# The second attention's units by token tile, the first stage's tail reordered, and the feed-forward scales sent ahead of a head's sums, in a two-layer language-model tower

## The chip, the cores and the metric

The kernel runs on the 8 cores of one Trainium2 chip. The batch has 4 sequences of 512 tokens; two cores share a sequence. Both compute what all its tokens need (first layer, keys and values of the second), and each finishes 256 of its rows. Cores exchange nothing. The metric is the device time of the slowest core in microseconds (us).

The engines: TensorE (PE in the profile; PEld is its weight load) multiplies matrices into PSUM, which has eight banks of 512 fp32 columns; VectorE (DVE), ScalarE (ACT) and GpSimd (POOL) work on elements, GpSimd in SBUF only; SyncE (SP) issues nearly all DMAs, in the order of its program. Each engine runs its own list in order and waits for semaphores.

## The reference

```
h = ts_w[buckets(x)] + pos_w[relative position]            # (4, 512, 512)
h = h + mla(layernorm(h))      # 16 heads, causal; low-rank q and kv, rotary part of 64, kv of 128
h = h + ffn(layernorm(h))      # int8 fake-quantised: scale = max|row| / 127 for x, w_gate_up, hidden, w_down
                               # silu(gate) * up, inner width 1408
h = h + attn1(layernorm(h))    # 16 query heads of 32, 8 key/value heads, rotary
h = h + ffn1(layernorm(h))     # ternary weights (c_fc, c_proj) scaled by mean|w|; relu^2 rounded to 255 steps
```

In `attn1` the sequence has four blocks of 128 and up to 8 are selected, so all are kept, and its mask ends as -10000 above the diagonal. The kernel stores tokens and some dimensions reversed; nothing below depends on that.

## The kernel before, in words

Five stages, `e`, `a`, `f`, `b` and `g`, with a barrier between two. For each stage and engine there is one function (`e_pe`, `a_dve`, ...) which lists that engine's work by hand. Semaphores carry the dependences. There is no planner: the order on each engine is the order of the source.

**Stage e** (0 to 95 us) builds h from bucket masks, takes the layernorm, makes the low-rank query and key inputs ("latents") of the four token tiles n = 0 to 3, and folds the weights of each of 16 heads into two products (`weights(h)`: TensorE, L615 and L620; ScalarE copies them out, L382 and L384, the first of them for a DMA to a scratch in DRAM, L274). For a tile: `raw(n)` projects; `rope_key(n)` (VectorE, L534 to L539) rotates the shared key into KP; `turn(n)` (TensorE, L667 to L671) transposes key and latents, and waits for KP; `high(n)` (ScalarE, L414 to L419) writes their high parts, and `low(n)` (VectorE, L546 to L551) the rests. fp32 operands are split into two fp32r numbers in this way all through the first attention. The first stage also does two query halves in advance, j = 0 and 2: `rope(j)` (VectorE, L1036 to L1042, six instructions, ends in the sum QPF), `rope_high(j)` (ScalarE, L1055, two copies), `rope_low(j)` (VectorE, L1048). The tail of `e_dve` is rope(0), rope_low(0), rope(2), rope_key(3), rope_low(2), low(3); that of `e_act` has latents(3), rope_high(2), weights(13), high(3), weights(14, 15); that of `e_pe` has weights(12, 13), turn(3), weights(14, 15).

**Stage a** (95 to 324 us) runs 16 heads (h), each a round of scores, softmax, normalising on GpSimd (L1091), transposes, values and projection. Beside it go jobs for later layers. One is the fake quantisation of the feed-forward weights: heads 0 to 5 take row maxima in 30 pieces (`weight_peak`), head 6 makes scales and reciprocals (`weight_scales`, L845 to L850), and from head 7 on GpSimd multiplies 27 turned pieces, three a head, by the reciprocals (`weight_mul`, L866) and VectorE rounds them a head later (L871). The reciprocals lie by row on partitions and are wanted along the columns, on every partition: four DMAs write them to DRAM (`scale_scr`, L825 and L826, semaphore `fw_scr`), and one of 1664 KB reads them back into all partitions of SW (L829). The other job is the sum of |w| of the last layer's weights, in 32 loads of 256 KB through a ring of four slots of WVO: `sum_load` (SyncE, L799) waits for the slot's last user; `sum_act` (ScalarE, L805) sums, three a head from head 4 on. `weight_sync(h)` is SyncE's part of a head; in `a_sync` it comes behind the loads of the next head's attention weights (L278, L282). SyncE runs about a head ahead of the engines. On GpSimd a head is: normalise four tiles, `weights_low` (VOL; on GpSimd only for heads 0 to 6, on VectorE, L1071, from 7 on), three `weight_mul`, `split_weights(h + 2)`, `split_rope_weights`.

**Stage f** (324 to 390 us) is the first feed-forward layer, with the keys and values of the second attention.

**Stage b** (390 to 486 us) is the second attention for the core's two token tiles t. Query products of tile t land in PSUM bank 1 + t. VectorE rotates (`rotate`, `query_sum`), ScalarE writes high parts (L1969), VectorE the rests (`low(t, g)`, L1900, g a half of the heads), TensorE turns four stacks at a time (chunk c; L2041, banks 5 to 7), ScalarE copies them to QT1 (L1976, `b_stacked`). Then 16 units m, each two query heads of one tile: `scores(m)` (TensorE, L2070, two banks of 0 to 3); `top(m)` (VectorE, L1930); `exps(m)` (ScalarE, L2002); `turn(m)` (TensorE, L2082, banks 4 and 5), copied out by VectorE (L1949) and ScalarE (L2010); `values(m)` (TensorE, L2094, banks 6 and 7); `norm_out(m)` (VectorE, L1938 and L1941). In TensorE's loop turn runs 2 steps behind scores and values 3; norm_out is 4 behind in VectorE's. Unit m is head pair hp and tile t by `hp, t = divmod(m, QT)`, QT = 2, so the two tiles alternate. Each step also carries one piece of the last layer's weights through a ring of three slots of GW: load (SyncE), `piece_round` (GpSimd, L957), `piece_cut(m)` (VectorE, L963, in step m), `piece_out(m - 1)` (ScalarE, L973, in step m), which frees the slot. There are 16 pieces.

**Stage g** is the last feed-forward layer for the 256 rows. The diff doesn't touch it.

## Time and profile before

| | us |
|---|---|
| runs of the kernel | 523.12, 525.69, 527.31; median 525.69 |
| the profiled execution's own time | 524.13 |
| its span, first to last instruction, on the slowest core (core 2) | 522.3 |
| spans of the eight cores | 508.1 to 522.3 |
| busy on core 2: PE, PEld, DVE, ACT, POOL | 461.2, 337.4, 367.7, 257.0, 194.7 |
| stages e, a, f, b, g on core 2, rounded | 95, 229, 66, 96, 36 |

The profile is of one execution, on its slowest core. Times in the views are us from the first instruction. The granted clock is the share of TensorE's full clock that the chip's throttle let through; it takes two levels, 1.00 (2.4 GHz) and 0.50 (1.2 GHz), and a stretch that has both shows a mean. The views used are the page's 40 slices, the spans of the cores, the chain of waits (followed back from the last instruction), the timeline of one engine, the DMA issues with their time to landing, and the busy time by window.

### The profile page before, as it was taken

Reading aid. Unit: us, or ns where it says so; the run is one execution under the profiler, and the core shown is the slowest. Engines: PE = TensorE matmul, PEld = TensorE weight load, DVE = VectorE, ACT = ScalarE, POOL = GpSimd, SP = SyncE. Lnnn points to the kernel's source line nnn. Section 1 sums busy time; section 2 is a strip of 40 time slices with the busy share of each in tenths; the row PEclk is TensorE's granted clock in tenths of the full one; section 3 lists DMA queues with packets and bytes.
Section 4 is the critical chain, followed back from the end, with each engine's and each line's share of the span. In section 5 each row is a group of like instructions: output and inputs, shape, how many; then the busy total and the mean of one; then the engine's idle time right before and its main releaser. Section 6 shows DMA issues by size and latency. Waiting matters only on the chain.

```text
span 522.3 us, 7909 instructions; the slowest of 8 cores (508.1 to 522.3 us)
## 1 busy us (share of the span) xinstructions
PE 461.2 (88%) x2740; PEld 337.4 (65%) x2740; DVE 367.7 (70%) x787; ACT 257.0 (49%) x582; POOL 194.7 (37%) x252
## 2 busy tenths in 40 slices
PE   2899998779999999799989998698889699999896
PEld 1345565568787778688777787354445489998473
DVE  4996438488888877878888766987857575783354
ACT  2354356343444565455555664343334784684153
POOL 0012133043434323677776665854434022230111
PEclk9999999999999999889999999999999685798999
DMA  7972664443446659145554332760000044240001
GB/s 182 282 220 46 193 196 121 126 128 115 114 115 183 179 100 276 61 147 159 159 158 136 122 110 94 246 214 0 0 1 1 1 159 124 82 161 2 0 1 40
DMA packets 36406, 62.10 MB, mean 119 GB/s; under 512 B 3984, under 2 KB 17296, under 8 KB 36112
## 3 DMA queue, kind: packets, MB, share of 16 engines
q1 hardware_dynamic: 36224, 61.35, 40.1%
q10 hardware_dynamic: 144, 0.26, 0.4%
q8 instruction: 22, 0.36, 0.3%
q14 instruction: 16, 0.13, 0.1%
HBM read 57.90 MB, written 3.70 MB: 118 GB/s over the span
## 4 chain that ended last, share of the span: by engine, by line
PE 44%; DVE 29%; ACT 9%; DMA 6%; issue 5%; POOL 5%; PEldq 2%; POOLq 1%; SPq 0%; ACTq 0%; PEld 0%; DVEq 0%
PE PS L1024 5%; PE PS L1026 5%; DVE QPF L1039 5%; PE PS L1025 5%; PE PS L2094 4%; PE PS L630 3%; PE PS L2082 2%; PE PS L656 2%; PE PS L1561 2%; DVE QPS L1048 2%; DMA SW<-scale_scr 2%; DVE NMX L1119 2%; PEldq L154 2%; DVE QPF L1042 2%; PE PS L620 2%
## 5 line engine op out<-in xcount | busy, mean ns | idle before, releaser
L1091 POOL TENSOR_SCALAR PR<-PR,RSUM 128x128 f32<-128x128 f32 (+1 forms) x64 | 35.1, 556 | 100.4 <-DVE RSUM L1125 100.2
L1209 ACT ACTIVATE PR<-PS,NMX 128x128 f32<-128x128 f32 (+1 forms) x64 | 33.5, 526 | 49.6 <-DVE NMX L1119 49.2
L866 POOL TENSOR_TENSOR FW<-FW,SW 128x704 f32<-128x704 f32 (+1 forms) x27 | 44.7, 1681 | 5.4 <-DMA SW<-scale_scr 5.4
L957 POOL TENSOR_SCALAR GW<-GW,WSC 128x1024 f32<-128x1024 f32 x16 | 18.8, 1174 | 58.0 <-DMA GW<-in_c_fc 30.4
L2094 PEld LDWEIGHTS PS<-VB,PT 128*128 128x128 f32 x256 | 35.6, 222 | 1.3 <-issue 1.2
L1198 ACT ACTIVATE PTH<-PS 128x256 fp32r<-128x256 f32 (+2 forms) x48 | 23.5, 491 | 25.9 <-PE PS L1295 25.8
L2094 PE MATMUL PS<-VB,PT 128*128 128x33 f32 x256 | 35.5, 299 | 0.8 <-DVE RS L1941 0.8
L1024 PE MATMUL PS<-OPS,QNH 128*128 128x128 f32 (+1 forms) x64 | 25.2, 393 | 11.5 <-ACT PR L1209 9.9
L1133 DVE TENSOR_TENSOR PTL<-PS,PTH 128x256 fp32r<-128x256 f32 (+2 forms) x48 | 26.6, 553 | 6.6 <-ACT PTH L1198 6.2
L1119 DVE TENSOR_REDUCE NMX<-PS 128x1 f32<-128x128 f32 (+1 forms) x64 | 29.3, 479 | 0.7 <-PE PS L1283 0.6
L1930 DVE TENSOR_REDUCE NM<-PS 128x2 f32<-128x1024 f32 x16 | 19.5, 1222 | 12.6 <-PE PS L2070 12.5
L1039 DVE TENSOR_TENSOR QPF<-PS,TRIG 32x256 f32<-32x256 f32 x64 | 26.9, 421 | 2.0
L1024 PE MATMUL PS<-VOH,OTH 128*128 128x512 f32 x64 | 26.0, 406 | 2.0 <-DVE OTL L1141 2.0
L805 ACT ACTIVATE WVO<-WVO 128x512 f32<-128x512 f32 x32 | 20.0, 627 | 12.8 <-DMA WVO<-in_c_projT 7.9
L615 PE MATMUL PS<-WKV,WQN 128*128 128x128 f32 x96 | 15.6, 304 | 11.7 <-DMA WOT<-in_woT 10.1
L630 PE MATMUL PS<-MSK,TAB 128*32 128x512 bf16 x384 | 23.6, 382 | 2.5 <-DVE MSK L498 2.5
L1295 PE MATMUL PS<-CST,PR 128*128 128x128 f32 x144 | 24.0, 275 | 1.9 <-DVE PTL L1133 1.9
L1125 DVE RECIPROCAL RSUM<-SUM 128x1 f32<-128x1 f32 x64 | 9.1, 158 | 23.2 <-ACT PR L1209 23.1
L1026 PE MATMUL PS<-VOH,OTL 128*128 128x512 f32 x64 | 25.3, 395 | 0.0
L1025 PE MATMUL PS<-VOL,OTH 128*128 128x512 f32 x64 | 25.3, 395 | 0.0
L1024 PE MATMUL PS<-PTH,OPS 128*128 128x256 f32 (+1 forms) x66 | 21.6, 328 | 3.3 <-DVE PTL L1133 3.3
L615 PEld LDWEIGHTS PS<-WKV,WQN 128*128 128x128 f32 x96 | 13.5, 211 | 15.7 <-DMA WOT<-in_woT 10.1
(252 smaller groups left out, 1392.3 us busy)
## 6 DMA issues: line engine op xcount, KB each, us to landing
FW<-in_w_gate_up SPq DMA_DIRECT2D x22, 256.0 KB, 2.9
FW<-in_w1T SPq DMA_DIRECT2D x16, 352.0 KB, 3.1
WOT<-in_woT SPq DMA_DIRECT2D x16, 256.0 KB, 5.0
WVO<-in_c_fc SPq DMA_DIRECT2D x16, 256.0 KB, 5.4
WVO<-in_c_projT SPq DMA_DIRECT2D x16, 256.0 KB, 3.9
GW<-in_c_fc SPq DMA_DIRECT2D x8, 512.0 KB, 4.3
GW<-in_c_projT SPq DMA_DIRECT2D x8, 512.0 KB, 3.6
SW<-scale_scr SPq DMA_DIRECT2D x2, 1664.0 KB, 8.6
```

The source lines that it names most:

```text
L615: mm = eng.matmul(PS[:, QK_BANK, k * P:(k + 1) * P], WQN[:, u, k * P:(k + 1) * P], WKV[:, u, 0, :], start=True, stop=True)
L630: mm = eng.matmul(PS[32 * r:32 * r + 32, n % 2, :], TAB[:, part, q, :], MSK[:, q, r * S:(r + 1) * S], start=(q == 0 and part == 0), stop=( ...
L866: eng.tensor_tensor(w, w, piece_rows(i)[0], ALU.mult).then_inc(fw_mul, 1)
L1024: eng.matmul(out, lhs[0], rhs[0], start=start, stop=False, skip_group_check=skip)
L1025: eng.matmul(out, lhs[0], rhs[1], start=False, stop=False, skip_group_check=skip)
L1026: return eng.matmul(out, lhs[1], rhs[0], start=False, stop=stop, skip_group_check=skip)
L1039: eng.tensor_tensor(QPF[other:other + ROPE // 2, :], rope_psum(j)[r:r + ROPE // 2, :], TRIG[r:r + ROPE // 2, 1, q], ALU.mult).then_inc(qp_ ...
L1091: eng.tensor_scalar(PR[:, i, 0:(i + 1) * P], PR[:, i, 0:(i + 1) * P], RSUM[:, u, i:i + 1], 1.0, ALU.mult, ALU.mult).then_inc(pn_ready, 1)
L1119: eng.tensor_reduce(NMX[:, u, i:i + 1], PS[:, bank, col:col + (i + 1) * P], AX, ALU.max, negate=True)\
L1133: eng.tensor_tensor(PTL[:, 0:i + 1, i * P:(i + 1) * P], PS[:, PTB, col:col + (i + 1) * P].rearrange("p (k q) -> p k q", q=P), PTH[:, 0:i + ...
L1209: eng.activation(PR[:, i, 0:(i + 1) * P], PS[:, bank, col:col + (i + 1) * P], ACT.Exp, bias=NMX[:, u, i:i + 1], accum_out=SUM[:, u, i:i + ...
L2094: mm = eng.matmul(PS[:, 6 + m % 2, r * (HD + 1):(r + 1) * (HD + 1)], PT1[:, m % 3, r, c * P:(c + 1) * P], VB[:, c, hp, :], start=(c == 0), ...
```

## The change

Three edits.

First stage: VectorE's tail becomes rope(0), rope_low(0), rope_key(3), rope(2), low(3), rope_low(2); in ScalarE's, rope_high(2) goes behind high(3).

First attention: in `weight_sync` of head 8 the read of the reciprocals into SW, with its wait for the four writes, goes ahead of the three sum loads.

Second attention: the units go through all eight head pairs of tile 0, then those of tile 1. The second tile's four chunks of stacks are turned inside the unit loop, two behind scores(1) and two behind turn(0), into banks 6 and 7; ScalarE copies them in its steps 0 and 1, behind the exponentials; VectorE makes the last rests behind the first maximum. Cuts and outs of the weight pieces come one step later. The waits of the loop are changed to match.

```
--- before.py
+++ after.py
@@ -452,9 +452,9 @@
             squares(3)
             weights(12)
             latents(3)
-            rope_high(eng, 2)
             weights(13)
             high(3)
+            rope_high(eng, 2)
             weights(14, 15)
 
         def e_dve(eng):
@@ -598,10 +598,10 @@
             eng.wait_ge(trig_loaded, 16)
             rope(eng, 0)
             rope_low(eng, 0)
+            rope_key(3)
             rope(eng, 2)
-            rope_key(3)
+            low(3)
             rope_low(eng, 2)
-            low(3)
 
         def e_pe(eng):
             def weights(*heads):
@@ -814,6 +814,9 @@
 
             for i in head_pieces(h):
                 ring_load(eng, i)
+            if h == SCALE_AT + 2:
+                eng.wait_ge(fw_scr, 64)
+                eng.dma_start(SW[:, :], scale_scr[1:2].to_broadcast([P, ROWS1 + ROWS2])).then_inc(fw_rows, 16)
             for i in head_sums(h - 1):
                 sum_load(eng, i)
             scr = [scale_scr[r:r + 1, c0:c1].rearrange("o (p t) -> (o p) t", p=P)
@@ -824,9 +827,6 @@
                 for r in range(2):
                     eng.dma_start(scr[2 * r], FSC[:, r, 0:T1]).then_inc(fw_scr, 16)
                     eng.dma_start(scr[2 * r + 1], FSC[:, r, T1:]).then_inc(fw_scr, 16)
-            if h == SCALE_AT + 2:
-                eng.wait_ge(fw_scr, 64)
-                eng.dma_start(SW[:, :], scale_scr[1:2].to_broadcast([P, ROWS1 + ROWS2])).then_inc(fw_rows, 16)
             if h == NH:
 
                 eng.wait_ge(fw_mul, TURNED)
@@ -1858,6 +1858,10 @@
         OUT_BANK = (7, 4)
         QCHUNKS = NH // 4
 
+        def stack_bank(i):
+
+            return 5 + i % 3 if i < QCHUNKS else 6 + i % 2
+
         def b_sync(eng):
             for i in range(GRING, PIECES):
                 piece_load(eng, i)
@@ -1920,7 +1924,6 @@
             rotate(1)
             query_sum(1)
             low(1, 0)
-            low(1, 1)
 
             def top(m):
 
@@ -1932,7 +1935,7 @@
 
             def norm_out(m):
 
-                hp, t = divmod(m, QT)
+                t, hp = divmod(m, NH // 2)
                 eng.wait_ge(b_values_ps, m + 1)
                 o = PS[:, 6 + m % 2, 0:2 * (HD + 1)].rearrange("p (r d) -> p r d", d=HD + 1)
                 eng.reciprocal(RS1[:, m % 2, :], o[:, :, HD]).then_inc(b_recip_ready, 1)
@@ -1951,10 +1954,12 @@
             for m in range(UN + LN):
                 if m < UN:
                     top(m)
+                if m == 0:
+                    low(1, 1)
                 if LT <= m < UN + LT:
                     turned(m - LT)
-                if m < PIECES:
-                    piece_cut(eng, m)
+                if 1 <= m <= PIECES:
+                    piece_cut(eng, m - 1)
                 if m >= LN:
                     norm_out(m - LN)
 
@@ -1974,7 +1979,7 @@
                     i = QCHUNKS * t + c
                     eng.wait_ge(b_stack_ps, i + 1)
                     eng.activation(QT1[:, 4 * c:4 * c + 4, t * P:(t + 1) * P],
-                                   PS[:, 5 + i % 3, :].rearrange("p (g q) -> p g q", q=P), ACT.Copy).then_inc(b_stacked, 1)
+                                   PS[:, stack_bank(i), :].rearrange("p (g q) -> p g q", q=P), ACT.Copy).then_inc(b_stacked, 1)
 
             key_inputs_act(eng, 3)
             eng.activation(HP, H[:, 0:QT, :], ACT.Copy, scale=CST[:, C_OWN:C_OWN + 1]).then_inc(own_rows_ready, 1)
@@ -1990,8 +1995,6 @@
             high(1, 0)
             stacks(0, 1)
             high(1, 1)
-            stacks(1, 0)
-            stacks(1, 1)
 
             def exps(m):
 
@@ -2014,8 +2017,11 @@
                     turned(m - LT)
                 if m < UN:
                     exps(m)
-                if 1 <= m <= PIECES:
-                    piece_out(eng, m - 1)
+                if m < 2:
+
+                    stacks(1, m)
+                if 2 <= m < PIECES + 2:
+                    piece_out(eng, m - 2)
 
             for t in range(QT):
                 eng.wait_ge(b_out_ps, t + 1)
@@ -2029,16 +2035,17 @@
             mm.then_inc(b_project_ps, 1)
 
         def b_pe(eng):
-            def stacks(t):
-
-                for c in range(QCHUNKS):
+            def stacks(t, g):
+
+                for c in range(QCHUNKS // 2 * g, QCHUNKS // 2 * (g + 1)):
                     i = QCHUNKS * t + c
                     if c % (QCHUNKS // 2) == 0:
                         eng.wait_ge(b_low, i // (QCHUNKS // 2) + 1)
                     if i >= 3:
-                        eng.wait_ge(b_stacked, i - 2)
+
+                        eng.wait_ge(b_stacked, i - 2 if i < QCHUNKS + 2 else i - 1)
                     for k in range(4):
-                        mm = eng.transpose(PS[:, 5 + i % 3, k * P:(k + 1) * P],
+                        mm = eng.transpose(PS[:, stack_bank(i), k * P:(k + 1) * P],
                                            STK[:, 4 * c + k, :, :].rearrange("p x d -> p (x d)").bitcast(F32), ident)
                     mm.then_inc(b_stack_ps, 1)
 
@@ -2051,21 +2058,22 @@
             query_products_pe(eng, 1)
 
             eng.wait_ge(k_stacked, 2 * NT)
-            stacks(0)
-            stacks(1)
-
-            eng.wait_ge(b_stacked, QT * QCHUNKS)
-            eng.wait_ge(k_stacked, 2 * NT)
+            stacks(0, 0)
+            stacks(0, 1)
+
             eng.wait_ge(k_rotations, 3 * NT)
             eng.wait_ge(k_values_ready, NT)
             eng.wait_ge(mean_ready, 1)
-            eng.wait_ge(b_rotations, 3 * QT)
 
             def scores(m):
 
-                hp, t = divmod(m, QT)
+                t, hp = divmod(m, NH // 2)
                 if m >= 2:
                     eng.wait_ge(b_exp_ready, 2 * m - 2)
+                else:
+
+                    eng.wait_ge(b_rotations, 3 * m + 3)
+                eng.wait_ge(b_stacked, QCHUNKS * t + hp // 2 + 1)
                 for r in range(2):
                     mm = eng.matmul(PS[:, 2 * (m % 2) + r, :], QT1[:, 2 * hp + r, t * P:(t + 1) * P],
                                     KT1[:, hp, :], start=True, stop=True)
@@ -2077,6 +2085,9 @@
                 if m >= 1:
                     eng.wait_ge(b_turned0, m)
                     eng.wait_ge(b_turned1, m)
+                else:
+
+                    eng.wait_ge(b_stacked, QCHUNKS)
                 for r in range(2):
                     for c in range(TT):
                         mm = eng.transpose(PS[:, 4 + r, c * P:(c + 1) * P], PE1[:, m % 3, r, c * P:(c + 1) * P], ident)
@@ -2084,11 +2095,13 @@
 
             def values(m):
 
-                hp, t = divmod(m, QT)
+                t, hp = divmod(m, NH // 2)
                 eng.wait_ge(b_turned0, m + 1)
                 eng.wait_ge(b_turned1, m + 1)
                 if m >= 2:
                     eng.wait_ge(b_out_ready, m - 1)
+                else:
+                    eng.wait_ge(b_stacked, QT * QCHUNKS)
                 for r in range(2):
                     for c in range(TT):
                         mm = eng.matmul(PS[:, 6 + m % 2, r * (HD + 1):(r + 1) * (HD + 1)],
@@ -2101,11 +2114,13 @@
                     scores(m)
                 if LT <= m < UN + LT:
                     turn(m - LT)
+                if 1 <= m <= 2:
+                    stacks(1, m - 1)
                 if m >= LV:
                     values(m - LV)
             for t in range(QT):
 
-                eng.wait_ge(b_out_ready, UN - 1 + t)
+                eng.wait_ge(b_out_ready, NH // 2 * (t + 1))
                 for k in range(KT):
                     mm = eng.transpose(PS[:, 4 + t, k * P:(k + 1) * P], AO[:, t, k * P:(k + 1) * P], ident)
                 mm.then_inc(b_out_ps, 1)
```

## Rows read from the trace of the kernel before

In a timeline a line is: start us, us, engine, line, operation, out<-in, shapes, xcount [idle before <-releaser]. SPq is SyncE issuing DMAs. A line of the chain of waits is start, us, what. A line of the DMA issues ends in KB each and median us from issue to landing. A line by window is: window, length, then busy us (and count) of PE, PEld, DVE, ACT and POOL, the granted clock, the share of the DMA engines, and GB/s.

**Rows 1.** Timeline 78 to 104 us of TensorE (PE), then of ScalarE (ACT)
```profile
84.87 1.04 PE L620 MATMUL PS<-WOT,WKV 128*128 128x512 f32 x2
...
88.22 0.33 PE L667 MATMUL PS<-CST,KP 128*128 128x128 f32 x1 [2.32 <-DVE KP L539]
...
90.07 1.92 PE L620 MATMUL PS<-WOT,WKV 128*128 128x512 f32 x2
...
86.53 0.85 ACT L1055 ACTIVATE QPS<-QPF 64x256 fp32r<-64x256 f32 x2 [1.00 <-DVE QPF L1042]
...
93.92 0.69 ACT L384 ACTIVATE WVO<-PS,SML 128x512 f32<-128x512 f32 x1 [0.55 <-PE PS L620]
```

**Rows 2.** SyncE's queue by timeline, chain of waits, DMA issues, 180 to 225 us
```profile
189.77 0.43 SPq L826 DMA_DIRECT2D scale_scr<-FSC  x1
...
192.73 8.44 SPq L799 DMA_DIRECT2D WVO<-in_c_fc  x3
...
201.22 10.69 DMA SW<-scale_scr
...
scale_scr<-FSC SPq DMA_DIRECT2D x2, 2.0 KB, 4.5
```

**Rows 3.** Timeline 183 to 252 us of GpSimd (POOL), then of VectorE (DVE)
```profile
202.31 1.60 POOL L1091 TENSOR_SCALAR PR<-PR,RSUM 128x128 f32<-128x128 f32 x3 [3.46 <-DVE RSUM L1125]
...
212.05 5.36 POOL L866 TENSOR_TENSOR FW<-FW,SW 128x704 f32<-128x704 f32 x3 [5.41 <-DMA SW<-scale_scr]
...
219.24 1.40 POOL L1091 TENSOR_SCALAR PR<-PR,RSUM 128x128 f32<-128x128 f32 x3
...
234.83 1.41 POOL L1091 TENSOR_SCALAR PR<-PR,RSUM 128x128 f32<-128x128 f32 x3 [2.46 <-DVE RSUM L1125]
...
249.26 1.42 POOL L1091 TENSOR_SCALAR PR<-PR,RSUM 128x128 f32<-128x128 f32 x3 [2.46 <-DVE RSUM L1125]
...
213.06 2.82 DVE L1048 TENSOR_TENSOR QPS<-QPF,QPS 64x256 fp32r<-64x256 f32 x2 [0.20 <-ACT QPS L1055]
```

**Rows 4.** Timeline 400 to 450 us, TensorE (PE)
```profile
404.25 1.95 PE L2041 MATMUL PS<-CST,STK 128*128 128x128 f32 x16
...
407.97 1.09 PE L2041 MATMUL PS<-CST,STK 128*128 128x128 f32 x8 [1.78 <-DVE STK L1900]
...
411.93 2.07 PE L2070 MATMUL PS<-KT,QT 128*128 128x512 f32 x4 [0.69 <-ACT QT L1976]
...
416.79 1.91 PE L2082 MATMUL PS<-CST,PE 128*128 128x128 f32 x8
...
422.33 0.70 PE L2070 MATMUL PS<-KT,QT 128*128 128x512 f32 x2
...
422.87 1.03 PE L2082 MATMUL PS<-CST,PE 128*128 128x128 f32 x8
...
427.96 1.94 PE L2094 MATMUL PS<-VB,PT 128*128 128x33 f32 x16 [0.62 <-DVE RS L1941]
...
432.07 3.46 PE L2094 MATMUL PS<-VB,PT 128*128 128x33 f32 x16
```

**Rows 5.** Timeline 400 to 450 us of ScalarE (ACT), then of VectorE (DVE)
```profile
408.05 0.63 ACT L1969 ACTIVATE STK<-RS 128x512 fp32r<-128x512 f32 x1
...
411.90 1.28 ACT L2002 ACT_TABLE_LOAD   x1
...
414.45 1.27 ACT L2002 ACTIVATE PE<-PS,NM 128x512 f32<-128x512 f32 x2 [1.27 <-DVE NM L1930]
...
417.34 1.05 ACT L973 ACTIVATE CFQ<-GW 128x1024 fp32r<-128x1024 f32 x1
...
413.19 1.22 DVE L1930 TENSOR_REDUCE NM<-PS 128x2 f32<-128x1024 f32 x1 [3.78 <-PE PS L2070]
...
423.75 0.69 DVE L963 TENSOR_SCALAR GW<-GW 128x1024 f32<-128x1024 f32 x1 [1.99 <-POOL GW L957]
```

**Rows 6.** Busy time by window, second attention, core 2
```profile
436.00:440.00 4.00, 4.00 (x20) 3.80 (x19) 2.82 (x5) 1.72 (x4) 1.46 (x2) 0.50 0.42 131
```

More of the change, by code:

```diff
@@ L600, in e_dve @@
             rope_low(eng, 0)
+            rope_key(3)
             rope(eng, 2)
-            rope_key(3)
+            low(3)
             rope_low(eng, 2)
-            low(3)
         def e_pe(eng):
@@ L1859, in tower_kernel, with stack_bank @@
         QCHUNKS = NH // 4
+        def stack_bank(i):
+            return 5 + i % 3 if i < QCHUNKS else 6 + i % 2
         def b_sync(eng):
@@ L1922, in b_dve @@
             low(1, 0)
-            low(1, 1)
             def top(m):
@@ L1953, in b_dve @@
                     top(m)
+                if m == 0:
+                    low(1, 1)
                 if LT <= m < UN + LT:
                     turned(m - LT)
-                if m < PIECES:
-                    piece_cut(eng, m)
+                if 1 <= m <= PIECES:
+                    piece_cut(eng, m - 1)
                 if m >= LN:
@@ L1992, in b_act @@
             high(1, 1)
-            stacks(1, 0)
-            stacks(1, 1)
             def exps(m):
@@ L2016, in b_act @@
                     exps(m)
-                if 1 <= m <= PIECES:
-                    piece_out(eng, m - 1)
+                if m < 2:
+                    stacks(1, m)
+                if 2 <= m < PIECES + 2:
+                    piece_out(eng, m - 2)
             for t in range(QT):
@@ L2031, in b_pe, with stacks @@
         def b_pe(eng):
-            def stacks(t):
-                for c in range(QCHUNKS):
+            def stacks(t, g):
+                for c in range(QCHUNKS // 2 * g, QCHUNKS // 2 * (g + 1)):
                     i = QCHUNKS * t + c
@@ L2053, in b_pe @@
             eng.wait_ge(k_stacked, 2 * NT)
-            stacks(0)
-            stacks(1)
-            eng.wait_ge(b_stacked, QT * QCHUNKS)
-            eng.wait_ge(k_stacked, 2 * NT)
+            stacks(0, 0)
+            stacks(0, 1)
             eng.wait_ge(k_rotations, 3 * NT)
@@ L2103, in b_pe @@
                     turn(m - LT)
+                if 1 <= m <= 2:
+                    stacks(1, m - 1)
                 if m >= LV:
```

30 lines of the change are left out of this document (18 added, 12 removed).

## The prediction

> **What bounds the kernel now.** I read the page's slices first, then the spans of the cores, the chain of waits, and then each place that the diff touches by the timeline of each engine. TensorE is busy nearly everywhere, so the question at each place is whether it stands still, or runs slowly, for want of something that the change brings earlier. Three places answer.
>
> The end of the first stage. TensorE finishes head 13's folded weights at 85.9 us (84.87 + 1.04) and stands 2.32 us until the turn of token tile 3, which waits for the tile's rotated key; VectorE makes that behind a whole query rotation [rows 1]. After the pause the same two products of a head take 1.92 us instead of 1.04. The stage ends with ScalarE's last copy at 94.61 us; the barrier follows at once.
>
> Head 7 of the first attention. SyncE issued the last write of the feed-forward scales at 189.77; it landed 4.5 us later, near 194.7. The read that spreads them over SW went out only at 201.22, because SyncE was held in three loads of sums from 192.73 to 201.17 (the last waits for ScalarE to free its slot), and took 10.69 us [rows 2]. GpSimd stood 5.41 us for it. Heads start 16.93 and then 15.59 us apart around that place (202.31, 219.24, 234.83), against 14.43 for the next (249.26) [rows 3].
>
> The start of the second attention. TensorE turns the second token tile's stacks at 407.97 (after 1.78 us of waiting) and later, and only when all eight are copied come the first scores, 411.93, though the first tile's stacks were turned by 406.20 [rows 4]. VectorE then stood 3.78 us before its first maximum, and waited 1.99 us at piece 3 of the last layer's weights [rows 5]. Core 2, the slowest, ran part of this stage at a granted clock of 0.50, the 1.2 GHz level [rows 6].
>
> **Part 1, the first stage's tail.** VectorE now makes the key's rotation right behind the first query half's low parts, at 83.5, so the key is ready about 85 and the turn is set by TensorE itself: 85.9 instead of 88.22, 2.3 us earlier. The rotation of query half 2 comes later by what the key's takes, up to 1.7 us (88.22 - 86.53: from that half's sum to the turn). Its sum let ScalarE start the high part at 86.53, so now near 88.2 [rows 1]; ScalarE does that copy after tile 3's own high parts, which end near 88.3, so this isn't late. But the copy's 0.85 us now stands ahead of the copies of heads 14 and 15. From the turn to the stage's end took 6.39 us (94.61 - 88.22). Add 0.85; take off the 0.88 of slow matmuls if the pause that preceded them is gone: 6.4, end at 92.3, a gain of 2.3. If they stay slow it is 1.4. VectorE's low parts of tile 3 and of half 2 come behind, and end by about 90, under head 15's products. I take 2.3, ends 1.4 and 2.4. No DMA is moved here; the stores follow ScalarE's copies.
>
> **Part 2, the scales ahead of the sums.** SyncE now waits at 192.7 for the four writes (194.7), issues the read there, 6.5 us earlier, and then the three sum loads. What queues behind the new wait is the first of them (2 us late, and ScalarE first wants it in the next head, ten microseconds on); the last was waiting until 201 anyway. The next head's weights go out as before. With 10.69 us of flight the scales land by 205.4; GpSimd reaches its first product at 206.64 (212.05 - 5.41) [rows 3]. Its pause goes whole, with 1.2 us to spare. Flight beside three weight pieces issued just before may be longer, flight without the last of the sum loads shorter; I keep the same time.
>
> GpSimd's 5.41 us are not the gain, as TensorE was partly busy meanwhile. The gain is read from head starts: two periods of 16.93 + 15.59 = 32.52 become two of 14.43, 28.86, so 3.7 us. The regular head holds everything that head 7 will hold (three products on GpSimd right behind the last normalising), and so their effect on VectorE. Ends: 2.5, if the second period stays long, and 5.4, if the whole pause comes out. I take 3.7.
>
> The row beside this: VectorE's two QPS subtractions took 2.82 us at 213.06, while GpSimd was in its products (212.05 to 217.41) [rows 3]. The Trainium skill (SBUF — State Buffer, section "SBUF: two separate sides") says that a VectorE instruction with two SBUF inputs and a GpSimd one exclude each other for a whole instruction. That speaks against the move: the products now meet VectorE's subtraction of VOL instead. By the rule at its worst the time would be 521.5, by the regular head's row 516.7.
>
> **Part 3, the second attention.** With durations of [rows 4, 5]: scores of units 0 and 1 go at 406.2, 0.70 us each, done by 407.6 (unit 1 needs the second tile rotated, which it is before its stacks are built). TensorE then turns two of the second tile's stacks at 407.97, done 409.1. VectorE's first maximum runs 407.9 to 409.1, low part to 409.8, second maximum to 411.0. ScalarE loads its table (1.28) after its last high part (408.05 + 0.63), to 410.0, exponentials of unit 0 (1.27) to 411.3, two stack copies (1.1, an estimate from those exponentials of the same tiles) to 412.3, exponentials of unit 1 to 413.5, two more copies to 414.5, its turned half to 415.0, unit 2's exponentials to 416.2, then piece 0 out (1.05) by 417.2. TensorE: scores 2 at 411.3, turn 0 to 413.0, the last two stacks to 414.0, scores 3 to 414.7, turn 1 (after ScalarE) 415.0 to 416.0, values of unit 0 from 416.0.
>
> New waits: the last stacks stand between turn 0 and scores 3 and wait for ScalarE's copies; ScalarE's copies stand ahead of its turned half. Both are in the times above. No matmul is added: sixteen units and eight chunks of stacks as before.
>
> Is that gain kept? Piece 0's slot is free at 417.2 instead of 418.39 (417.34 + 1.05). Piece 3 could be cut 5.36 us after that (423.75 - 418.39: load and rounding), so at 422.6 now, but it is wanted one unit later than before. Unit 0's output and then the values of unit 2 follow it: 423.7, where they were at 427.96 [rows 4]. Gain 4.2. If the clock is low over the front, its matmuls cost about twice (scores 2.07 for four instead of 0.70 for two, a turn 1.91 instead of 1.03): values of unit 0 at 419.0, piece 0 out at 419.3, values of unit 2 near 425.8, gain 2.2. If the ring of three slots paces all units, the gain is the shift of piece 0 (-0.9) and one unit less behind the last cut, about 2.7: 1.8. Between these, 1.8 and 4.2, I take 3.0. Ordering by token tile saves nothing at the end: both output turns still come behind the last unit's values.
>
> **The sum.** 2.3 + 3.7 + 3.0 = 9.0 us. The stages between are chains that start at a barrier and so move whole. Against the profiled execution: 524.13 (a span of 522.3 and 1.8 around it) gives 515.1. That execution is 1.6 below the median of the three, 525.69; from the median it is 516.7. The ends: 1.4 + 2.5 + 1.8 = 5.7, 520.0; 2.4 + 5.4 + 4.2 = 12.0, 513.7. A measurement of this kernel can tell about 1% (5.3 us) from no change.
>
> **The rivals.** (a) The sum holds near its middle: 516.7, chance 0.62.
>
> (b) The small ends: clock low at the front, ring as pacemaker, second head period still long: 520.0. For it: 0.50 in rows 6 and VectorE's 1.99 at the ring. Against: two of three places have a plain pause in front of a waiting TensorE. 0.19.
>
> (c) GpSimd's products block VectorE: each is 5.36 / 3 = 1.79 us [rows 3]; if three of VectorE's instructions with two SBUF inputs wait for a whole one each in head 7, and the regular period holds one such wait already, head 7 lasts 14.43 + 3.6 = 18.0, 1.1 more than its 16.93. With the second period as it is, part 2 gives -1.1 instead of 3.7, and the time is 521.5. Against: the regular head meets the same and takes 14.43. 0.04.
>
> (d) The clock falls for longer: in the second attention at 0.50, values of a unit take 3.46, a turn 1.91, scores 1.2, against 1.9, 1.03 and 0.70: 2.9 us more for each unit [rows 4, 6]. Place: units 3 to 10, after the pause at 409.1 to 411.3 and the ring's wait. It ends slower than before from four more slow units on the slowest core (11.6 - 9.0 = 2.6): 528.3. For it: rows 6. Against: the new order has fewer pauses there, not more. 0.03. The Trainium skill (TensorE: Matmul & The Clock Gate, "HAM oscillation — how this bites in real kernels") says that such pauses return the array to its lower clock and that the work behind them pays; by it the front would be at the lower level, part 3 would give 2.2, and the sum would be 517.5.
>
> (e) The low clock goes on the slowest core, with the pauses: three slow units fewer, 8.7 more: 508.0. 0.09.
>
> (f) The scales still land late, or the change does nothing at head 7 because the writes land late: part 2 gives 1, 519.4. 0.03.
>
> **How the numbers follow.** Predicted 516.7. The range: (a), (b) in part, (e) in part: 511.0 to 521.0. Faster by over 1% (under 520.4): (a) 0.62, (e) 0.09, (f) 0.03, and half of (b), 0.09, less 0.02 for (a)'s edge: 0.81. Within 1%: the rest of (b), (c) and the edge: 0.16. Slower: 0.03.
>
> **What would show it.** Right: no wait of TensorE's key turn on KP, stage end near 92.3; the SW read issued near 194.7, GpSimd's first product near 206.6, head 8 starting 14.4 us behind head 7; the first scores about 0.2 us behind the first tile's stacks, the values of unit 2 some 19.5 us after the first stack turn (23.7 before). Wrong: a later first exponential than 411 on the old scale, SW landing after 206.6, a granted clock of 0.50 for more than four units on the slowest core, or the last cut waiting on the ring for each third unit longer than now.

## The result, and the profile after

The changed kernel takes 517.63 us (median of 20 runs) against 524.65 for the kernel before (20 runs beside them): ratio 0.9885, 95% interval 0.9849 to 0.992, so 4.2 to 7.9 us less. Executed once more beside other kernels (`after_more`) it gave 0.9827 (0.9774 to 0.988). The profiled execution took 516.13 (524.13 before), with a span of 514.3 on its slowest core, now core 6 (522.3, core 2). The mean span of the eight cores went from 515.1 to 507.9.

Core against core is no fair comparison of a stage here, as each meets the low clock elsewhere. I therefore read each milestone on all eight cores and took means. Ratios and their intervals count only executions in which neither die ran long at a lower granted clock than the other; the profiled ones of `p2`, `p3_more` and `sw_input` have two to four such cores, and of `p2` nothing behind the first attention is compared.

| mean of 8 cores, us | before | after | forecast of the difference |
|---|---|---|---|
| end of the first stage | 93.5 | 91.6 | -2.3 |
| head 7 to head 10 starting | 47.4 | 45.5 | -3.7 |
| first stack turn to the values of unit 2 | 23.5 | 19.8 | -4.2 |
| first stack turn to the output turns | 68.4 | 63.4 | -3.0 |

The three stretches (the last row holds the one above it) gained 1.9 + 1.9 + 5.0 = 8.8 us, but the mean span only 7.1: the rest of the kernel took 1.7 us longer, where the forecast had the stages between "move whole".

First stage, timeline of TensorE and then of ScalarE, kernel after, core 6. Against [rows 1]: the key's turn (L667) waits for nothing, and the two products behind it keep the full clock.

```profile
84.89 1.05 PE L620 MATMUL PS<-WOT,WKV 128*128 128x512 f32 x2
85.78 0.27 PE L667 MATMUL PS<-CST,KP 128*128 128x128 f32 x1
...
89.44 0.91 PE L615 MATMUL PS<-WKV,WQN 128*128 128x128 f32 x6 [1.42 <-ACT WQKE L382]
90.18 1.02 PE L620 MATMUL PS<-WOT,WKV 128*128 128x512 f32 x2
...
87.92 0.86 ACT L1055 ACTIVATE QPS<-QPF 64x256 fp32r<-64x256 f32 x2
88.80 0.49 ACT L382 ACTIVATE WQKE<-PS 128x384 f32<-128x384 f32 x1
...
91.24 0.69 ACT L384 ACTIVATE WVO<-PS,SML 128x512 f32<-128x512 f32 x1 [0.37 <-PE PS L620]
```

The copy of 0.86 that now stands ahead of ScalarE's copies of head 14 is on the path: TensorE waits 1.42 us behind it (L382). From the turn to the end it is 6.15 us (91.93 - 85.78), where the forecast had 6.4.

The scales, timeline of SyncE's queue and of GpSimd, kernel after, core 6. Against [rows 2, 3]: the read goes out before the sums, 7.06 us earlier by this core's clock than before on core 2, and yet GpSimd waits for it.

```profile
191.39 2.73 SPq L770 DMA_DIRECT2D FW<-in_w1T  x3
194.16 0.67 SPq L819 DMA_DIRECT2D SW<-scale_scr  x1
194.93 6.41 SPq L799 DMA_DIRECT2D WVO<-in_c_fc  x3
...
202.49 1.59 POOL L1091 TENSOR_SCALAR PR<-PR,RSUM 128x128 f32<-128x128 f32 x3 [3.46 <-DVE RSUM L1125]
...
207.75 5.46 POOL L866 TENSOR_TENSOR FW<-FW,SW 128x704 f32<-128x704 f32 x3 [0.94 <-DMA SW<-scale_scr]
...
217.42 1.41 POOL L1091 TENSOR_SCALAR PR<-PR,RSUM 128x128 f32<-128x128 f32 x3 [2.46 <-DVE RSUM L1125]
...
232.79 1.41 POOL L1091 TENSOR_SCALAR PR<-PR,RSUM 128x128 f32<-128x128 f32 x3 [1.02 <-DVE RSUM L1125]
```

The transfers of the tile SW, same kernel and core (the second read, much later, took 6.7):

```profile
DMA to landing us min/median/max: 6.7/10.1/13.5
```

The read's flight is 13.5 us here and 13.5 to 17.8 on the eight cores (mean 15.3); before it was 8.9 to 12.0 (10.8). Flight is counted from the start of the issuing instruction; that one took 0.3 to 3.1 us itself (mean 1.4), before 0.4. GpSimd still waits 0.9 to 4.6 us (mean 2.8, before 5.6). The sum loads, now behind the read, land late too: from head 7's start to head 10's ScalarE waits 7.5 us for them in the mean of the cores, before 3.2. On core 0:

```profile
207.73 0.64 ACT L805 ACTIVATE WVO<-WVO 128x512 f32<-128x512 f32 x1 [1.56 <-DMA WVO<-in_c_fc]
...
223.83 0.63 ACT L805 ACTIVATE WVO<-WVO 128x512 f32<-128x512 f32 x1 [2.27 <-DMA WVO<-in_c_fc]
```

The second attention, timelines of TensorE, ScalarE and VectorE, kernel after, core 6, against [rows 4, 5]:

```profile
405.74 1.95 PE L2048 MATMUL PS<-CST,STK 128*128 128x128 f32 x16
407.44 1.18 PE L2078 MATMUL PS<-KT,QT 128*128 128x512 f32 x4
409.47 1.09 PE L2048 MATMUL PS<-CST,STK 128*128 128x128 f32 x8 [0.85 <-DVE STK L1904]
412.81 0.73 PE L2078 MATMUL PS<-KT,QT 128*128 128x512 f32 x2 [2.25 <-ACT PE L2005]
...
418.54 1.87 PE L2107 MATMUL PS<-VB,PT 128*128 128x33 f32 x16
...
425.84 1.94 PE L2107 MATMUL PS<-VB,PT 128*128 128x33 f32 x16 [0.89 <-DVE RS L1944]
...
411.50 1.26 ACT L2005 ACTIVATE PE<-PS,NM 128x512 f32<-128x512 f32 x2
...
418.52 1.07 ACT L973 ACTIVATE CFQ<-GW 128x1024 fp32r<-128x1024 f32 x1
...
424.67 0.69 DVE L963 TENSOR_SCALAR GW<-GW 128x1024 f32<-128x1024 f32 x1 [1.85 <-POOL GW L957]
```

The first scores come 1.70 us behind the first stack turn (7.68 before on core 2), the first exponential at 5.76 (10.20), the values of unit 2 at 20.1 (23.7). The cut of piece 3 still waits 1.85 us for the ring, and TensorE stands 0.89 behind it. From the first stack turn to the values of unit 2 the granted clock was 0.78 or 0.79 on six of the eight cores before (0.93 on two); now it is 1.00 on four and 0.91 or 0.92 on four. Busy time by window, same core (columns as in the front matter), against [rows 6]: low clock in parts, no stretch of it for long.

```profile
404.00:426.00 22.00, 17.59 (x115) 14.46 (x113) 15.56 (x23) 18.04 (x30) 1.12 (x1) 0.92 0.15 49
426.00:452.00 26.00, 26.00 (x201) 24.58 (x201) 20.99 (x38) 20.89 (x31) 8.95 (x8) 0.93 0.46 145
```

### The profile page after: what moved, and what is told of

It reads as the page before. It is cut to its first block, busy times and chain, and to the rows that moved or that the text cites. A ratio compares the mean times of both kernels' runs of the same rounds, so it can differ in the third digit from the quotient of the medians.

```text
span 514.3 us, 7924 instructions; the slowest of 8 cores (502.6 to 514.3 us)
## 1 busy us (share of the span) xinstructions
PE 452.4 (88%) x2740; PEld 329.1 (64%) x2740; DVE 364.2 (71%) x787; ACT 256.1 (50%) x582; POOL 194.3 (38%) x252
## 4 chain that ended last, share of the span: by engine, by line
PE 37%; DVE 30%; ACT 11%; DMA 9%; issue 5%; POOL 4%; PEldq 2%; SPq 1%; POOLq 1%; ACTq 0%; PEld 0%; DVEq 0%
PE PS L1024 5%; PE PS L1026 4%; PE PS L1025 4%; DVE QPF L1039 3%; PE PS L656 3%; PE PS L1561 3%; DVE NMX L1119 3%; DVE QPS L1048 2%; DMA GW<-in_c_projT 2%; ACT PR L1209 2%; PE PS L630 2%; DMA WVO<-in_c_fc 2%; DVE MSK L498 2%; PE PS L2107 2%; DVE OTL L1141 2%
## 5 line engine op out<-in xcount | busy, mean ns | idle before, releaser
L1209 ACT ACTIVATE PR<-PS,NMX 128x128 f32<-128x128 f32 (+1 forms) x64 | 33.4, 525 | 48.4 <-DVE NMX L1119 48.2
L1198 ACT ACTIVATE PTH<-PS 128x256 fp32r<-128x256 f32 (+2 forms) x48 | 23.4, 488 | 23.2 <-PE PS L1295 23.1
L2107 PE MATMUL PS<-VB,PT 128*128 128x33 f32 x256 | 32.4, 284 | 2.6 <-DVE RS L1944 2.5
L2107 PEld LDWEIGHTS PS<-VB,PT 128*128 128x128 f32 x256 | 31.8, 203 | 3.8 <-issue 3.7
L805 ACT ACTIVATE WVO<-WVO 128x512 f32<-128x512 f32 x32 | 20.0, 627 | 20.2 <-DMA WVO<-in_c_fc 10.9
L630 PE MATMUL PS<-MSK,TAB 128*32 128x512 bf16 x384 | 25.4, 405 | 2.5 <-DVE MSK L498 2.5
L1024 PE MATMUL PS<-VOH,OTH 128*128 128x512 f32 x64 | 25.8, 403 | 2.0 <-DVE OTL L1141 2.0
L838 DVE TENSOR_REDUCE FAM<-FW 128x1 f32<-128x512 f32 (+1 forms) x30 | 21.9, 730 | 2.5 <-DMA FW<-in_w_gate_up 1.9
L1024 PE MATMUL PS<-OPS,WH 128*128 128x512 f32 x48 | 21.0, 438 | 2.1 <-DVE OTL L1141 1.9
```

What stands on the lines that cost most here:

```text
L630: mm = eng.matmul(PS[32 * r:32 * r + 32, n % 2, :], TAB[:, part, q, :], MSK[:, q, r * S:(r + 1) * S], start=(q == 0 and part == 0), stop=( ...
L1024: eng.matmul(out, lhs[0], rhs[0], start=start, stop=False, skip_group_check=skip)
L1209: eng.activation(PR[:, i, 0:(i + 1) * P], PS[:, bank, col:col + (i + 1) * P], ACT.Exp, bias=NMX[:, u, i:i + 1], accum_out=SUM[:, u, i:i + ...
L2107: mm = eng.matmul(PS[:, 6 + m % 2, r * (HD + 1):(r + 1) * (HD + 1)], PT1[:, m % 3, r, c * P:(c + 1) * P], VB[:, c, hp, :], start=(c == 0), ...
```

## The experiments

Ratios are to the kernel before, run beside them. "Unit 2" is the time from the first stack turn to the values of unit 2, "out" that to the output turns, both means of eight cores.

**Each part alone.** `p1`: only the new order in `e_act` and `e_dve`. `p2`: only the moved read. `p3`: only the diff from `stack_bank` on, the shift of the pieces included.

> Only part 1, the first stage's tail. If the three parts add up as separate chains: the stage's last copy 1.9 us earlier in the mean of the eight cores (93.5 to 91.6 in the profiles of before and of the whole change), the time 1.5 to 2.3 lower, about 522.7 against 524.65. If the gain is given back at the next stage's start (its first normalising came 9.7 us behind the stage's end with the whole change, 9.35 before), the time is 0 to 1.5 lower. Heads 7 to 10 and the second attention as before.

> Only part 2, the scales' read ahead of head 8's three sum loads. Theory: the read is issued 7 us earlier but flies 13.5 to 18 us instead of 9 to 12, as it queues behind three weight pieces, so GpSimd still waits 1 to 4.6 us; head 7's start to head 10's takes 45.5 in the mean of the cores (47.4 before), the time 1.5 to 2.5 lower. Rival (the prediction's): 10.7 us of flight, no wait, 43.6 us, 3.7 lower.

> Only part 3, the second attention. Theory: the values of unit 2 come 19.8 us after the first stacks (23.5 before, mean of the cores), and the output turns 63 to 64 (68.4 before), the rest of the gain being fewer slow-clock units; the time 3.5 to 5.5 lower, about 520. If the slow units only fell by chance in the profile: 3 to 3.7 lower.

| | ratio (95%) | read from the profile |
|---|---|---|
| p1 | 0.9955 (0.9897 to 1.0013) | first stage ends at 91.3 |
| p2 | 1.0018 (0.9937 to 1.0099) | flight 12.4 to 17.4 us; head 7 to 10 45.1 |
| p3 | none, too few executions | unit 2 at 20.1, out at 62.3 |

Only the profiles place the parts: in time parts 1 and 2 are each too small for their few executions. Part 3 was executed again:

> Part 3 alone, once more with more rounds, since the first time gave no ratio. Theory: values of unit 2 near 20.1 us after the first stack turn and the output turns near 62 to 64 us after it (23.5 and 68.4 before), ratio to the kernel before 0.990 to 0.995. Rival (the low granted clock comes and goes by chance and makes up the difference between 3.4 and 6 us): output turns at 66 us or more behind the first stack turn, ratio 0.995 or above.

It gave 0.9908 (0.9855 to 0.9961), unit 2 at 20.2 and out at 62.9. It is the largest part, worth 2 to 8 us.

`p1` also measures chance: its second attention is that of the kernel before, yet it has unit 2 at 22.7 and out at 65.4 (23.5 and 68.4 before). So of the 5.0 us at the output turns up to 3 can be the draw of the one execution before; with `p1` as base the change gains 2.9 at unit 2 and 2.0 at the output turns.

**The read ahead of the weights too** (`sw_first`), all else as in the change:

```diff
+            if h == SCALE_AT + 2:
+                eng.wait_ge(fw_scr, 64)
+                eng.dma_start(SW[:, :], ...)
             for i in head_pieces(h):
                 ring_load(eng, i)
-            if h == SCALE_AT + 2:
...
```

> The whole change, with the scales' read also ahead of head 8's three weight pieces (1056 KB). Theory, the read queues behind those pieces: its flight falls by 3 us or more, to 10 to 13, GpSimd's wait before its first product is under 1 us on most cores, head 7 to head 8 takes 14.4 to 14.8, head 7 to 10 about 44; the time 1 to 2 below the whole change's. Rival, the flight is the read's own (1664 KB of scratch just written): still 13.5 to 18, the wait 1 to 4.6, no change of time. Rival 2, the pieces now come late instead: GpSimd waits for FW and not for SW.

SyncE's queue by timeline, and the waits of GpSimd from 196 to 250 us (what waited for what: us in all, times, longest), core 6:

```profile
193.78 0.32 SPq L817 DMA_DIRECT2D SW<-scale_scr  x1
194.15 1.61 SPq L770 DMA_DIRECT2D FW<-in_w1T  x3
195.86 4.06 SPq L799 DMA_DIRECT2D WVO<-in_c_fc  x3
```

```profile
POOL PR L1091 <- DVE RSUM L1125: 18.9, 8, 3.5
POOL FW L866 <- DMA FW<-in_w1T: 1.1, 2, 0.9
```

The read went out at about the same time, but flew 9.5 to 16.0 us (mean 11.9, against 15.3 behind the three pieces of 352 KB), and GpSimd waits for it on no core. Before its first product it now waits for a weight piece instead, 0.6 to 1.6 us on five of the cores: that is rival 2, in small. Head 10 starts 44.2 us behind head 7 (45.5 with the change). Ratio 0.9862 (0.9798 to 0.9926); from the change itself the time doesn't tell it apart, the profile does.

**No waiting for the read at all** (`sw_input`; it leaves out that the first scaling of the weights uses their reciprocals):

```diff
+            if h == SCALE_AT:
+                eng.dma_start(SW[:, :], <rows of w1T>).then_inc(fw_rows, 16)
-            if h == SCALE_AT + 2:
-                eng.wait_ge(fw_scr, 64)
-                eng.dma_start(SW[:, :], scale_scr[1:2]...)
```

> The whole change, but SW is filled at head 6 from rows of an input instead of from the scales at head 8; it leaves out that the first scaling of the feed-forward weights uses the reciprocals. Nothing waits for that read any more. Theory (the flight of the late read is what kept part 2 below its forecast): GpSimd has no wait for SW in head 7, its first product comes 4.5 to 5 us after the start of head 7 (7.09 in the mean of the cores with the change), head 8 starts 14.4 us after head 7 (15.40) and head 10 starts 43.6 to 44.2 us after head 7 (45.54): 1.3 to 1.9 us less. Rival (GpSimd's products hold VectorE up, whenever the scales land): head 10 stays at 45 us or more behind head 7 although GpSimd no longer waits. Time 1 to 2 us below the whole change.

Both halves told something. Heads 7 to 10 take 43.9 us (43.7 without the two cores that ran them at a clock of 0.81), only 0.2 less than with `sw_first`: that is about the floor, and GpSimd's products don't hold VectorE up for more when the scales are early. But the kernel is slower than before where it should have been faster, 1.005 (0.9997 to 1.0102), and the loss lies ahead of head 7: heads 0 to 7 take 106.5 us, 98.5 with the change, and the whole difference lies in heads 4 and 5 (7.0 and 1.2). The read stood at 163.77 ahead of loads that VectorE wanted (timeline of VectorE, core 6):

```profile
178.40 0.89 DVE L837 TENSOR_REDUCE FAM<-FW 128x1 f32<-128x704 f32 x1 [6.93 <-DMA FW<-in_w_down]
```

So the large read delays whatever is issued behind it; in SyncE's part for head 8 that is the sum loads, which have more slack, and in that for head 6 it is a load without any.

**Is it the order of the units, or the shift of the pieces?** `pieces_old` (and the same again as `old_piece2`) is the change with the pieces at their old steps; `pieces_only` is the kernel before with the shift alone:

```diff
-                if 1 <= m <= PIECES:        # pieces_old, the cut
-                    piece_cut(eng, m - 1)
+                if m < PIECES:
+                    piece_cut(eng, m)
-                if 2 <= m < PIECES + 2:     # and the copy out
-                    piece_out(eng, m - 2)
+                if 1 <= m <= PIECES:
+                    piece_out(eng, m - 1)
```

> The whole change, but the pieces of the last layer's weights are cut and put out one unit earlier, as they were before. Theory (hand timeline of part 3: the front is set by the scores and stacks, and the ring of three slots asks for piece 3 later than it did): the cut of piece 3 comes one unit earlier and waits longer for its load, 3 us or more instead of 1.85; the values of unit 2 follow the first stack turn by 20 to 21 us instead of 19.8, and the output turns come 0 to 1 us later. Rival (the shift of the pieces is what part 3 gains from): the values of unit 2 come 2 us or more later than with the whole change.

> The whole change with the pieces of the last layer's weights cut and put out one unit earlier, as they were before, a second time, since the first had few rounds and its time (ratio 0.9856) did not show the 4 to 5 us that its profile lost. Theory (the shift of the pieces carries most of part 3: cut 3 stands ahead of a maximum and waits 2.6 us for the ring): values of unit 2 23.4 us after the first stack turn again, output turns near 68, time 4 us or 0.8% above the whole change beside it. Rival (that execution fell by chance into the low granted clock): values of unit 2 at 20 us, and the same time.

> The kernel before, in which only the pieces of the last layer's weights are cut and put out one unit later. Theory (the shift alone carries most of part 3): values of unit 2 come 20 to 21 us after the first stack turn (23.5 before), output turns at 62 to 65 (68.4), ratio 0.990 to 0.994. Rival 1 (the order by token tile is what gains): 23 us and 68, ratio 1. Rival 2 (it takes both: an early first score and a cut that does not wait): 22 us and 66, ratio 0.996.

> The whole change once more, as the measure for the three kernels beside it. Values of unit 2 19.4 to 20.1 us after the first stack turn, output turns 62 to 64 us, VectorE's cut of piece 3 waiting 1 to 2 us for the ring, ratio to the kernel before 0.985 to 0.992.

| | order by tile | pieces later | unit 2 | out | ratio (95%) |
|---|---|---|---|---|---|
| before | no | no | 23.5 | 68.4 | 1 |
| pieces_only | no | yes | 23.0 | 66.9 | 1.0001 (0.9959 to 1.0042) |
| pieces_old | yes | no | 23.4 | 68.1 | 0.9856 (0.9788 to 0.9924) |
| old_piece2 | yes | no | 21.7 | 67.0 | 0.9899 (0.9838 to 0.996) |
| after | yes | yes | 19.8 | 63.4 | 0.9885 (0.9849 to 0.992) |
| after_more | yes | yes | 20.4 | 66.5 | 0.9827 (0.9774 to 0.988) |

The shift alone gives nothing in time and 0.5 us at unit 2: my theory for `pieces_only` fell. The order alone gives 0.1 to 1.8 us of the 3.7 at unit 2; both together give 3.1 to 3.7. For `pieces_old` the rival came; the repeat lies between its theory and its rival; and `after_more` missed its own expectation, with the output turns 2.5 us later than the upper end. `pieces_old` on core 6, by the timelines of VectorE and TensorE and by window:

```profile
422.27 0.69 DVE L963 TENSOR_SCALAR GW<-GW 128x1024 f32<-128x1024 f32 x1 [2.57 <-POOL GW L957]
422.89 1.23 DVE L1933 TENSOR_REDUCE NM<-PS 128x2 f32<-128x1024 f32 x1
...
417.90 1.07 PE L2093 MATMUL PS<-CST,PE 128*128 128x128 f32 x8 [1.62 <-ACT PT L2013]
418.81 3.04 PE L2107 MATMUL PS<-VB,PT 128*128 128x33 f32 x16
...
424.36 3.46 PE L2107 MATMUL PS<-VB,PT 128*128 128x33 f32 x16
```

```profile
404.00:425.00 21.00, 16.29 (x88) 14.13 (x86) 13.76 (x19) 15.60 (x25) 1.99 (x2) 0.78 0.21 69
425.00:450.00 25.00, 25.00 (x166) 23.85 (x165) 17.55 (x31) 16.61 (x26) 6.12 (x7) 0.77 0.39 112
```

With an earlier first score, the cut of piece 3 is reached earlier too, but its load is not there: it waits 2.6 us with unit 4's maximum queued behind it. But that wait is not what loses most. It is there on all sixteen cores of the two executions (2.1 to 3.7 us), and unit 2 follows the granted clock of the front: at 19.9 to 21.9 on the nine cores with 0.92 or more, at 24.8 to 25.8 on the five with 0.72 or 0.73. On those five, as on this core, the low clock sets in 14.6 to 15.0 us behind the first stack turn, with the values of unit 0 (3.04 instead of 1.87), before the waiting cut, which gets its piece at 17.4 to 17.8, has held anything up. What stands ahead of it is a pause of TensorE of 1.4 to 1.7 us, behind ScalarE's copy of piece 0 in its earlier place; with the change this pause is 0.4 to 0.9 us, and none of its sixteen cores has that second low stretch ahead of unit 2. `out_early`, below, has the long pause too and the full clock on seven cores. So that the two moves together keep the gain is shown; by which of them, the cut's or the copy's, the low clock comes is not.

The ratios alone don't tell the two placements apart (0.9899 against 0.9827 side by side, intervals that overlap; the first measurement of `pieces_old` was even the lower one). The mean span of the eight cores does, over the executions that the ratios count: 508.3 us for `after_more`, 510.7 for `old_piece2` beside it (three executions each, none of which is further than 0.3 from its mean). By this the shift is worth some 2.4 us where the order is by tile.

**Piece 0 out before the ring needs it.** `early_piece` (on top of `sw_first`) cuts and copies piece 0 ahead of the unit loop (the copy stands behind the high parts of tile 0, not of tile 1 as the expectation says); `out_early` (also on top of it) changes one step of ScalarE:

```diff
-                if 2 <= m < PIECES + 2:
-                    piece_out(eng, m - 2)
+                if 1 <= m <= PIECES:
+                    piece_out(eng, m - 1)
```

> The whole change with the scales' read ahead of head 8's three weight pieces, and piece 0 of the last layer cut by VectorE behind the low parts of token tile 0 and put out by ScalarE behind the high parts of tile 1, ahead of the unit loop; the other pieces one unit earlier than in the change. Theory (piece 3 waits for the slot that piece 0 frees at about 418.5, so freeing it near 410 takes the ring's wait away): VectorE's cut of piece 3 waits for nothing of the ring, the values of unit 2 come 18.0 to 19.0 us after the first stack turn (19.5 with that read placed so), against up to 1 us that piece 0's copy puts ahead of the first exponentials. Rival (the front is paced by ScalarE, and the ring's wait is hidden): the exponentials start 1 us later and all comes 0.5 to 1 us later, values of unit 2 at 20 us or more. Time by the theory 1 us below the kernel with that read placed so alone.

> The kernel with the scales' read ahead of head 8's weight pieces, in which the pieces are cut as in the change, but put out by ScalarE one unit earlier. Theory (cut 3 waits for the slot that piece 0 frees; what costs is a waiting cut ahead of a maximum): piece 0 is out near 415 instead of 418.5, VectorE's cut of piece 3 waits for nothing of the ring, values of unit 2 at 18.5 to 19.2 us after the first stack turn (19.5 with the later place), output turns 1 us earlier. Rival (piece 0's copy of 1.05 us stands ahead of ScalarE's turned half, which TensorE waits for): the two cancel, values of unit 2 at 19.5 to 20.5 us and no gain in time.

`early_piece`: no wait for the ring at piece 3 on any core, but the first scores come 0.6 us later (2.3 behind the first stack turn), unit 2 at 19.6, out at 63.1, ratio 0.9818 (0.9761 to 0.9874): the theory got the wait right and the gain wrong. `out_early` has the lowest ratio of the study, 0.9746 (0.9669 to 0.9823; median of its six executions 514.66 us), unit 2 at 19.2 and out at 59.4. Timelines of ScalarE (piece 0's copy), VectorE (the cut of piece 3) and TensorE (values of unit 2) on core 2, then two windows:

```profile
413.07 1.06 ACT L973 ACTIVATE CFQ<-GW 128x1024 fp32r<-128x1024 f32 x1
...
419.85 0.68 DVE L963 TENSOR_SCALAR GW<-GW 128x1024 f32<-128x1024 f32 x1
...
421.91 1.87 PE L2107 MATMUL PS<-VB,PT 128*128 128x33 f32 x16
```

```profile
404.00:425.00 21.00, 16.10 (x126) 14.35 (x125) 16.30 (x25) 19.97 (x32) 3.06 (x3) 1.00 0.32 92
425.00:450.00 25.00, 25.00 (x210) 23.92 (x209) 22.15 (x41) 21.13 (x32) 10.60 (x9) 1.00 0.56 175
```

Piece 0 leaves 10.3 us behind the first stack turn instead of 12.4, the cut of piece 3 waits for nothing on any core, TensorE has no pause behind it, and from unit 2 to the output turns the granted clock is 1.00 on all eight cores: 40.0 to 40.8 us, against 41.0 to 48.4 at 1.00 to 0.86 with the change. Most of the gain over the change (0.6 us at unit 2, 3.9 at the output turns, where the theory had 1 us) thus lies behind the front; against `sw_first`, on which it builds, it is 0.3 and 3.5. Its interval overlaps that of `after_more` beside it, but the mean span of the eight cores is 502.3 us over the three executions that the ratio counts, 508.3 for `after_more`: the gain isn't that of one execution. `early_piece` has no ring wait either, but TensorE still stands 0.71 us ahead of the values of unit 2 on its core 4, and four of its cores lose clock later:

```profile
423.42 1.94 PE L2109 MATMUL PS<-VB,PT 128*128 128x33 f32 x16 [0.71 <-ACT PT L2015]
```

```profile
428.00:436.00 8.00, 8.00 (x37) 7.70 (x37) 4.91 (x9) 4.72 (x8) 2.70 (x3) 0.50 0.34 129
```

On its core 0 the same pause (0.64) is followed by 1.00 throughout. A pause there is thus not always followed by the low clock; that no core of `out_early` had a pause ahead of unit 2 or the low clock behind it rests on one profiled execution.

## Why the prediction came out as it did

The forecast was a gain of 9.0 us and 516.7. Measured were 517.63, a gain of 4.2 to 7.9 by the ratio (and 6.3 to 12 in the second set); the range holds it. By the first ratio, applied to the median of three that the forecast started from, the time is 519.6, near rival (b) (520.0); by the second 516.6, which is (a). The measurements don't tell the two apart. Of (b)'s conditions the ring's wait (1.9 us in the mean of the cores) and a second head period still long (15.4 on core 6) are there; the low clock at the front is there on four of eight cores, at 0.92.

That the sum came out so near is in part luck. In the profiled executions parts 1 and 2 gave 0.4 and 1.8 us less than forecast and the stages between lost 1.7, while part 3 gave 2.0 more, in a stretch for which the forecast had no gain. Taking means over all the profiled executions with a part and over those without it (for part 3 without `p2`), the parts gave 2.0, 2.1 and, at the output turns, 3.4 us: 7.5 and not 9.0.

Part 1: mechanism right, 1.9 instead of 2.3. The turn no longer waits and the slow products are gone; the end near 92.3 became 91.9 on core 6. The missing 0.4 isn't tied to one row: the mean of the cores started from 93.5, not from core 2's 94.6.

Part 2 is where a step failed: "With 10.69 us of flight the scales land by 205.4". The prediction named the three weight pieces issued just before as a reason for a longer flight, and "flight without the last of the sum loads shorter", and kept the same time. The flight became 15.3; taken from ahead of the pieces it was 11.9 at the same time of issue. On core 6 SW landed at 207.7, by the prediction's own list ("SW landing after 206.6") a sign of being wrong. So GpSimd's pause didn't go whole, and heads 7 to 10 gave 1.9 us (45.5; the same stretch in four more executions with this placement took 44.0 to 45.1). With the read ahead of the pieces three kernels show 43.8 to 44.4, so 3.0 to 3.6 below the 47.4 before. The base varies too: in four executions with the old placement the stretch took 46.2 to 47.4. Mean against mean, the change gains 2.1 us here and the read ahead of the pieces 2.9; the 3.7 was somewhat above what the pause cost. One reason is the second period: the sum put it at 14.43, and from head 8 to head 9 it stayed at 15.0 to 15.2 even where the scales were early. ScalarE's wait for the sum loads, which the prediction took for harmless, rose from 3.2 to 7.5 us over these heads. What it costs wasn't tested by itself: `sw_input`, where it is 5.3, takes 0.2 us less over them than `sw_first`, where it is 7.0.

Rival (c), GpSimd's products blocking VectorE, didn't come: head 8 starts 14.1 to 14.5 us behind head 7 where the scales are early, as the regular head's row said [rows 3]. The Trainium skill's page SBUF — State Buffer, section "SBUF: two separate sides", has two such instructions exclude each other; whatever that costs here is inside those 14.1 to 14.5, and no measurement here takes it apart.

Part 3: the step by hand held where the clock was full: on core 2 the values of unit 0 come 11.8 us after the first stack turn, as in the forecast, and those of unit 2 18.8 (forecast 19.5). On core 6 the values of unit 2 come 20.1 us after the first stack turn (forecast 19.5 with the full clock, worse if low), the mean of the cores is 19.8, the gain to there 3.7 against 4.2 to 1.8. A part of that gain is clock, which the step by hand had only as its low case: the front was at 0.78 or 0.79 on six cores before and is at 0.91 or more on all. The place of the pieces, for which the forecast had "it is wanted one unit later", carries more than it was given: without the shift up to all of the gain is lost, but mostly with the clock and not in the wait for the ring, which is 1.9 us in the mean both before and after.

What went beyond is the stretch behind unit 2, 43.6 us instead of 44.8 in the mean. It follows the granted clock: over the 48 cores of six executions (`after`, `after_more`, `pieces_old`, `sw_first`, `early_piece`, `out_early`) it falls by 4.8 us for each 0.1 of clock (correlation -0.94). Between two single executions chance is as large as the change: `after_more` had 46.1 there, `p1` with the old code 42.7. But over all the executions that the ratios count the clock does go up: the mean over cores and whole span is 0.983 in 16 of the change and 0.969 to 0.972 in the three sets of the kernel before; with part 3 alone it is 0.981 (six executions), with part 1, part 2 or the shift alone 0.968 to 0.972. That stretch is (e), in small: low clock that goes with the pauses. The Trainium skill's page TensorE: Matmul & The Clock Gate, section "HAM oscillation — how this bites in real kernels", says that work behind a pause pays for it; the measurements agree in part: 40.0 to 40.8 us on all cores of `out_early`, where no pause of TensorE stood ahead of unit 2; with one, 40.4 to 51.7 us by core, so many cores paid and many did not. And nine cores of `pieces_old` and `old_piece2` had no pause there either, and took 40.0 to 48.8 us.

## What to carry to other kernels

A read that is issued earlier isn't there earlier by as much: count the bytes still on their way ahead of it and those that it pushes back, and put the one that is waited for ahead of the ones with slack. Where a wait for a ring slot stands ahead of work on the critical path, move the instruction that frees the slot, not only the one that waits. When units are reordered at the start of a stage, re-place everything interleaved with them: here the shift alone gave no time, and beside the new order it was worth some 2.4 us. And take the base from more than one execution: the same code differed by 3 us at the output turns.

## What was not expected of the hardware

One read of 1664 KB took 6.1 to 7.3 us where no other transfer was issued near it, 10.8 in the mean beside the loads that stood near it before, and 15.3 behind 1056 KB whose issue began 1.5 to 5.4 us ahead of it, with three more loads right behind. Put ahead of a load without slack, such a read held VectorE for 6.93 us and lengthened two heads by 8 us in all.

Cores of one execution differ by chance in the granted clock by more than the whole change is worth: in `after_more` the stretch from unit 2 to the output turns took 42.6 us on core 4 at 1.00 and 51.7 on core 0 at 0.80, with the same instructions. What ends the low clock on one core and not on another stays open.
